# Gathering the last two cold groups in pairs of transfers instead of fours

## What was changed

The number of gathers between two waits becomes a number for each cold group: four for group 2 as before, two for groups 3 and 4. The waits go from four to eight in these two groups. The gathers, their order and everything else stay as they are.

```diff
-BURST = 4
+BURST = {2: 4, 3: 2, 4: 2}
 ...
-                    if c > 1 and k % BURST == 0:
+                    if c > 1 and k % BURST[c] == 0:
                         b = c if k > 0 else c - 1
                         pool.wait_ge(s_rows[b], (k if k > 0 else KB) * DMA)
                     pool.indirect_dma_start(
```

## The computation

```python
e = jnp.stack([tbl_0[ids[:, 0]], ..., tbl_39[ids[:, 39]]], axis=1)      # 2048 x 40 x 32
xi, xj = e[:, iidx, :], e[:, jidx, :]                                     # all pairs i < j
z = jnp.einsum('bpd,pde,bpe->bp', xi, bilinear_matrices, xj)              # 2048 x 780
h = jnp.concatenate([z, dense_ctx], axis=1)
h = jnp.maximum(h @ W_top1 + b_top1, 0.0)
h = jnp.maximum(h @ W_top2 + b_top2, 0.0)
y = h @ W_top3
```

## Baseline

| what | before |
|---|---|
| time, median of 3 runs (lowest, highest) | 138.47 us (137.77, 138.84) |
| time of the profiled execution | 137.71 us |
| its span on the slowest core (core 1) | 135.5 us |
| spans of cores 0, 2, 3 | 127.5, 129.9, 133.6 us |
| spans of cores 4, 5, 6, 7 | 123.1, 124.1, 122.9, 124.0 us |
| TensorE matmul busy, core 1 | 112.0 us (83%) |
| VectorE busy, core 1 | 93.8 us (69%) |
| GpSimd busy, core 1 | 41.8 us (31%) |
| gathers, core 1 | 40, of 1026 ns mean |
| GpSimd idle until a gather landed, core 1 | 15.8 us, 6 times |

### Profiler output for the unedited kernel

One profiled execution on the slowest core, in us unless ns is written; L12 is line 12 of the kernel. 1 busy time (PEld: TensorE's weight loads), 2 busy tenths in 40 slices (PEclk: granted clock), 3 DMA queues, 4 the chain that ended last, 5 costly groups with the idle time before them and its releaser, 6 DMA issues.

```text
span 135.5 us, 2981 instructions; the slowest of 8 cores (122.9 to 135.5 us)
## 1 busy us (share of the span) xinstructions
PE 112.0 (83%) x1292; PEld 63.8 (47%) x1292; DVE 93.8 (69%) x125; ACT 18.5 (14%) x37; POOL 41.8 (31%) x47
## 2 busy tenths in 40 slices
PE   0189463969988789999359989889999999999993
PEld 0163242337535265836133545454455555555880
DVE  1049999194699979976075688899998788880200
ACT  0353054001030000101100010032210003001233
POOL 1787168720465656665573000000000000000000
PEclk9999995599999959999965899999999999999999
DMA  4799889998960100000101000000000000000000
GB/s 36 188 220 250 245 202 270 278 306 216 354 189 10 17 7 12 12 10 10 19 9 15 0 0 5 0 0 5 0 0 5 0 5 0 0 5 0 0 0 0
DMA packets 7489, 9.83 MB, mean 73 GB/s; under 512 B 2105, under 2 KB 6050, under 8 KB 7350
## 3 DMA queue, kind: packets, MB, share of 16 engines
q1 hardware_dynamic: 5408, 8.36, 22.4%
q0 software_dynamic: 1280, 0.66, 3.6%
q10 hardware_dynamic: 790, 0.63, 2.2%
HBM read 9.65 MB, written 0.00 MB: 71 GB/s over the span
## 4 chain that ended last, share of the span: by engine, by line
PE 65%; DVE 19%; issue 7%; another core or an unknown queue 4%; DMA 3%; ACT 1%; SPq 0%; DVEq 0%
PE Y L380 21%; PE Z L398 16%; DVE one L552 12%; PE L L421 9%; PE L L357 9%; DVE prod L584 6%; PE Z L357 4%; DMA idh<-ids_hot 3%; PE Y L421 3%; PE Y L432 2%; PE Y L440 1%; ACT h L511 0%; SPq L288 0%; ACT y_row L514 0%
## 5 line engine op out<-in xcount | busy, mean ns | idle before, releaser
L584 DVE TENSOR_TENSOR prod<-Y,xcols 128x1024 f32<-128x1024 f32 x42 | 49.4, 1219 | 13.4 <-PE Y L380 7.9
L329 POOL DMA_INDIRECT rows<-cold_rows,idx x40 | 41.1, 1026 | 28.1 <-DMA rows<-cold_rows,idx 15.8
L380 PE MATMUL Y<-xcols,mats 32*128 32x256 f32 (+1 forms) x440 | 32.1, 429 | 8.8 <-DVE prod L584 5.5
L552 DVE TENSOR_SCALAR one<-idb,count 125x1024 f32<-125x1024 f16 (+2 forms) x54 | 31.7, 657 | 2.3 <-issue 2.3
L398 PE MATMUL Z<-prod,sel 128*32 128x256 f32 x400 | 30.9, 400 | 1.6 <-issue 1.3
L380 PEld LDWEIGHTS Y<-xcols,mats 32*128 32x128 f32 (+1 forms) x440 | 19.0, 187 | 20.7 <-issue 20.1
L357 PE MATMUL L<-one,tab 125*32 125x256 f32 x292 | 24.4, 429 | 3.7 <-issue 3.6
L357 PEld LDWEIGHTS L<-one,tab 125*32 125x32 f32 x292 | 15.0, 123 | 11.7 <-issue 7.8
L398 PEld LDWEIGHTS Z<-prod,sel 128*32 128x32 f32 x400 | 11.4, 111 | 17.0 <-issue 8.1
L421 PE MATMUL L<-z,w_sb 128*128 128x256 f32 x40 | 13.2, 430 | 0.0
L490 ACT ACTIVATE z<-Z 128x256 f32<-128x256 f32 (+1 forms) x7 | 2.7, 383 | 57.7 <-PE Z L398 57.7
(11 more groups left out here) (26 smaller groups left out, 28.6 us busy)
## 6 DMA issues: line engine op xcount, KB each, us to landing
w_sb<-w SPq DMA_DIRECT2D x1, 1792.0 KB
tab<-tbl SPq DMA_DIRECT2D x9, 140.0 KB
mats<-m_wide SPq DMA_DIRECT2D x1, 1216.0 KB, 11.3
mats<-m_wide SPq DMA_DIRECT2D x1, 896.0 KB
tab<-tbl SPq DMA_DIRECT2D x7, 112.0 KB
rows<-cold_rows,idx POOLq DMA_INDIRECT x40
mats<-m_wide SPq DMA_DIRECT2D x1, 576.0 KB
w_sb<-w SPq DMA_DIRECT2D x1, 512.0 KB
```

The source lines that it names most:

```text
L329: pool.indirect_dma_start(out=rows[:, c, k, :], out_offset=None, in_=cold_rows, in_offset=bass.IndirectOffsetOnAxis(ap=idx[:, n:n + 1], ax ...
L380: last = pe.matmul(Y[c:c + width, 2 * ((2 * s + pair) % RING) + bank, half * BLK:(half + 1) * BLK], mats[D * r:D * (r + 1), u * P + c:u * ...
L552: last = dve.tensor_scalar(one[:, home(i, t), q0:q1, :], idb[:, i, q0:q1, :], count[:, pers.index(per), t:t + 1], None, ALU.is_equal)
L584: dve.tensor_tensor(prod[:, half, :, :].rearrange("p b (u c) -> p b u c", c=BLK), Y[:, pair:pair + 2, :].rearrange("p b (u c) -> p b u c", ...
```

## Measured

Run time went down by 6.5%.

The kernel became faster: 129.81 us (median of 4 runs, 128.46 to 130.51) against 138.66 us (median of 4, 137.77 to 138.99). The ratio is 0.935, with a 95% interval of 0.918 to 0.952.

A forecast was written before the change was run, and what follows sets the result against it. The prediction took core 1 to be bound, during the gathers, by products held until a burst lands; 2.4 us gained less 1.3 us lost gave about 1 us, so 137.4 us, range 134.0 to 140.2 us in 8 cases of 10.

The forecast's parts named there:

- The hold itself: VectorE, core 1: 4.37 us of idleness before the product at 67.89 us, read as held until the gather burst landed.
- The gathers end later, off the path: GpSimd: four added waits cost 1.32 us each, together 5.3 us; last gather near 77 us, not 71.8; no price.
- The size of the gain: VectorE, core 1: cutting a burst of four to a pair could shorten the hold at one stage by 2.4 us.
- The price of longer gathering: VectorE behind 72.54 us: gathers last 5.3 us longer, so a held product or two costs about 1.3 us.
- The sum: Whole kernel: 2.4 us gained less 1.3 us lost, about 1 us gained, giving 137.4 us.
- The way to the other side: Products until 77 us each held to the next landing: two or three stages of 3.74 us, adding 2 to 3 us.

## Afterwards

### Why the prediction was wrong

The main cause of the gain is the length of a burst of gathers. While cold groups 3 and 4 are gathered, semaphore steps that TensorE sends on one die's cores are held, before the change up to 3.76 us, with pairs up to 1.60 us; on the other die no step is over 0.09 us late. At times TensorE itself stops too. That the burst's length decides is shown from both sides: with bursts of eight the kernel took 147.32 us, and with fours, GpSimd idling ahead of each so that they came no faster than pairs, 136.73 (a ratio of 0.995, 0.987 to 1.003), beside 139.06 for the kernel before on the same chip, and with these gathers replaced by plain copies 127.94. The pairs themselves took 129.81 us in their own comparison, beside 138.66 before.

- **The hold itself: right.** The prediction read the unnamed idle time of 4.37 us ahead of a product as a wait for a burst to land. The matmuls that this product needed had ended at 64.50 us; their step was recorded at 67.87. So 3.37 us of the idle time were the hold, and about 1.0 us in front of it went by before the matmuls had ended. What is held, a semaphore step of TensorE, the prediction did not say.
- **The gathers end later, off the path: right.** It forecast the last gather at about 77 us instead of 71.8, with no price; it started at 77.4, and the transposes still found their rows.
- **The size of the gain: this step failed.** The prediction counted the hold at one stage, the one with the long unnamed wait (stage 6), took it to shrink by the two gathers that a burst loses, 2.4 us, and put the other stages at nothing. Both were too small. At stage 6 the hold went almost whole: its step was 0.04 us late with pairs instead of 3.37, and its products started 2.56 us after those of stage 5 instead of 6.73, a gain of 4.17 us. And stages 4, 5, 7 and 8, which depend on such steps too, gained another 4.22 us. In the profile theirs was 0.95 us with no releaser at stage 5, a wait for TensorE's matmuls at stages 4, 7 and 8, or nothing, where VectorE had one-hots to make. In all, on core 1 the products of stage 8 started 27.85 us after those of stage 3 before the change (48.15 to 76.00), and 19.46 us after them with it (46.92 to 66.38): 8.39 us gained, not 2.4.
- **The price of longer gathering: too high.** It charged 1.3 us for holds behind 72.54 us, where the products of stage 7 started before the change. From the products of stage 8 to those of stage 12, core 1 took 10.69 us before (76.00 to 86.69) and 11.11 us after (66.38 to 77.49): 0.42 us. Steps sent after a landing pass in time, and those sent in the first microsecond of a pair were at most 0.59 us late.
- **The sum.** 8.39 - 0.42, with 1.23 us by which core 1 was ahead at stage 3 already, is 9.20 us; its span fell by 9.1 us, from 135.5 to 126.4. The 1.23 us lie in front of the first changed wait, so they are luck of these two executions and not the change's. The slowest core after the change is core 3, and from core 1's 135.5 to its 127.8 us are 7.7 us.
- **The way to the other side: did not come.** It had every product wait for the next landing, so that stages become 3.74 us long. After the change stages 8 to 12 started 2.57 to 3.22 us apart on core 1.

The delay could have been sized in the trace of before, from a core that was not held. Core 4's VectorE, before the change, the products of stage 3 and of stage 8:

```profile
44.48 0.67 DVE L579 TENSOR_TENSOR prod<-Y,xcols 128x512 f32<-128x512 f32 x1
...
63.60 2.36 DVE L584 TENSOR_TENSOR prod<-Y,xcols 128x1024 f32<-128x1024 f32 x2 [0.34 <-PE Y L380]
```

That is 19.12 us with the same program and the same bursts, beside core 1's 27.85: 8.73 us of delay on the core that set the time, and the change removed 8.39 of them. That pairs would remove nearly all of it these rows could not tell.

TensorE's granted clock added to the delay, in what measure no run shows apart: on core 1 it was 0.88 and 0.76 of 2.4 GHz in the two windows from 48 to 76 us before the change, and 1.00 after it. The second fall, at 68.49 us, came while TensorE waited 3.77 us for the held-up product, and the sixteen matmuls that took 2.09 us at 69.26 had taken 1.15 at full clock at the stage before.

One more rival falls by the trace. In "Advanced Engine Details and Errata", Mode Summary under VectorE Performance Modes, the Trainium skill says that VectorE's second SBUF port is shared with GpSimd and that GpSimd's instructions and VectorE's two-port ones block each other. Here the large products took 1219 ns in the mean on the slowest core before the change and 1219 ns after it, so they were not drawn out; it was their starts that moved, and the one at 67.89 us came 0.02 us after the step that it waited for.

### What to carry to other kernels

Where an engine idles on some cores and not on others, with no releaser named, set the end of the work that it waits for beside the record of the semaphore's step, and take the size from the same stretch on an undisturbed core: that counts every stage, whatever name its wait bears. Software gathers that run beside a chain of small TensorE-to-VectorE hand-overs are worth trying in short bursts, each awaited, as long as their landing has slack: here 5.6 us later gathers bought 8.4 us of pace on a held core, and nothing on the cores of the other die. A wait can pay on an engine that is far off the critical path.

### What the runs showed of the hardware

That a semaphore step of TensorE can arrive microseconds late while GpSimd's gathers are in flight was not expected, nor that it happens on the four cores of one die alone: cores 0 to 3 in the runs before and after the change, cores 4 to 7 in the later set of runs, that of the kernel before among them. VectorE's steps did not show it: of the 50 products on core 1 before the change, 46 have a step recorded within 0.02 us of their end, and the other four have no record. The gathers themselves were not slower there: GpSimd's wait behind a four was 1.57 to 1.86 us on the held core 1 and 1.61 to 1.73 us on the undisturbed core 4.

TensorE itself was held too. Between 46 and 80 us it stopped for over 0.15 us at a time inside a stage's run of matmuls, with nothing to wait for: 5.09 us in 8 gaps on core 3 and 1.33 us in 2 on core 1 before the change, 0.37 us in one gap on cores 0 to 3 together after it, 3.26 to 6.68 us on each of cores 4 to 7 with bursts of eight, and never on an undisturbed core.

In "Perfetto Trace Analysis", Tensor Engine Instruction (MATMUL, LD_WEIGHTS), the Trainium skill says that a matmul's end in the profile is computed, and that its semaphore update goes out once PSUM has acknowledged the data, and then has to propagate. The records here agree that there is such a gap: 0.01 to 0.09 us on undisturbed cores, and beside bursts of four up to 3.76 us before the change and 5.15 us in the kernel with pairs in group 3 alone.

On the held cores the trace also lacks about half of the semaphore records, 986 against 1,971 to 1,990 on cores 1 and 4 to 7 before the change, most of them of landings of DMAs (513 against 1,452 to 1,471). Lost records and late steps go together: in the kernel whose groups 3 and 4 are plain copies, cores 4 to 7 lack records too (965 to 992 against 1,750 to 1,761), but only up to 46.2 us; behind that, where every step came in time, they have 424 to 445, beside 424 to 457 on cores 0 to 3. Every run on record comes with the profiler's spans and clocks of its cores, so the profiler's own part in the holds is an open rival: no run shows whether they are there without it. What in a gather holds the steps (the writing of its descriptors, its packets or its own semaphore steps), and why on one die, stays open too; it was not tried.
